# A sandwich block on eight cores: K projected first, three places for score rows, class weights turned by TensorE, other banks for the last FFN tiles

**Trace summary.** How to read it: one execution, slowest core, us unless ns; L and a number is a source line. 1 busy time by engine, 2 the same in 40 slices (tenths; PEclk the granted TensorE clock), 3 DMA queues, 4 the chain that set the end, 5 groups by cost and what they waited for, 6 DMA issues and landing times.

```text
span 772.0 us, 13236 instructions; the slowest of 8 cores (755.5 to 772.0 us)
## 1 busy us (share of the span) xinstructions
PE 574.5 (74%) x4320; PEld 267.4 (35%) x4320; DVE 371.4 (48%) x762; ACT 259.0 (34%) x383; POOL 228.4 (30%) x286
## 2 busy tenths in 40 slices
PE   0098993999999869788974561646886999999842
PEld 0033441444444335353532230312332444444310
DVE  3212220215442213676773363372525688888841
ACT  3035542555453325444343110122121233333320
POOL 1018851874000204221213240525230132222222
PEclk9999996999999969898997685767798999999986
DMA  8986889647642386778678999989999999996221
GB/s 185 172 163 202 208 109 185 172 125 185 133 111 49 74 204 203 250 214 281 200 223 262 241 192 118 178 168 228 153 202 310 187 232 236 237 238 160 80 70 54
DMA packets 151580, 138.91 MB, mean 180 GB/s; under 512 B 120888, under 2 KB 121912, under 8 KB 151004
## 3 DMA queue, kind: packets, MB, share of 16 engines
q1 hardware_dynamic: 133388, 80.78, 48.5%
q0 software_dynamic: 12256, 40.18, 22.8%
q10 hardware_dynamic: 5872, 17.12, 7.8%
HBM read 70.67 MB, written 49.55 MB: 156 GB/s over the span
## 4 chain that ended last, share of the span: by engine, by line
PE 30%; DVE 23%; DMA 22%; issue 9%; SPq 8%; ACT 4%; ACTq 2%; POOL 1%; DVEq 1%; POOLq 0%
PE ps L337 18%; DMA ry<-rt 7%; PE ps L347 6%; DMA pcimg<-rt 4%; DVE stt L490 4%; DVE stt L491 3%; SPq L251 3%; PE ps L429 3%; DMA rk<-pcimg 3%; SPq L244 3%; DVE smx L545 2%; DMA rk<-vimg 2%; DMA simg<-rs 2%; DMA rw<-cimg 2%; DVE smx L540 2%
## 5 line engine op out<-in xcount | busy, mean ns | idle before, releaser
L337 PE MATMUL ps<-ry,rw 128*128 128x512 f16 x960 | 230.5, 397 | 52.1 <-DMA ry<-rt 38.2
L337 PEld LDWEIGHTS ps<-ry,rw 128*128 128x128 f16 x960 | 93.7, 101 | 169.8 <-issue 74.0
L347 PE MATMUL ps<-rw,ry 128*128 128x512 f16 x448 | 114.5, 411 | 16.6 <-ACT rk L690 13.2
L347 PEld LDWEIGHTS ps<-rw,ry 128*128 128x128 f16 x448 | 44.0, 104 | 77.2 <-issue 37.0
L407 PE MATMUL ps<-rk 112*64 112x64 f16 x1024 | 25.5, 206 | 54.3 <-DVE rk L570 22.8
L429 PE MATMUL ps<-rq,rw 128*128 128x512 f16 x256 | 64.6, 398 | 0.0
L429 PE MATMUL ps<-rw 128*128 128x512 f16 x256 | 63.2, 392 | 0.0
L513 DVE CAST rs<-ps 128x896 f16<-128x896 f32 x28 | 30.5, 1091 | 65.8 <-PE ps L366 54.3
L504 DVE RECIPROCAL stt<-stt 128x1 f32<-128x1 f32 x28 | 4.6, 163 | 111.0 <-ACT stt L679 111.0
L892 POOL TENSOR_SCALAR ry<-rx,cst 128x512 f16<-128x512 f32 x32 | 26.2, 820 | 103.7 <-ACT rx L739 103.1
L739 ACT ACTIVATE rx<-ps,cst 128x512 f32<-128x512 f32 x32 | 21.8, 685 | 104.5 <-PE ps L337 64.8
(11 more groups left out here) (88 smaller groups left out, 736.6 us busy)
## 6 DMA issues: line engine op xcount, KB each, us to landing
rx<-xs SPq DMA_DIRECT2D x28, 512.0 KB, 4.5
plimg<-rw ACTq DMA_DIRECT2D x32, 260.0 KB, 4.2
pcimg<-rt ACTq DMA_DIRECT2D x16, 520.0 KB, 5.1
vimg<-rv SPq DMA_DIRECT2D x28, 256.0 KB, 4.0
simg<-rs SPq DMA_DIRECT2D x32, 224.0 KB, 3.3
cimg<-rs SPq DMA_DIRECT2D x16, 448.0 KB, 4.4
rk<-vimg POOLq DMA_DIRECT2D x32, 224.0 KB, 10.8
rk<-vimg SPq DMA_DIRECT2D x32, 224.0 KB, 4.8
```

The lines of the kernel that those rows point to most:

```text
L337: mm = e.matmul(pbank(n), w[:, wof:wof + 128], ry[:, (g % 4) * 4096 + ic * 512:(g % 4) * 4096 + (ic + 1) * 512], start=(ic == 0), stop=(ic ...
L347: mm = e.matmul(pbank(n), ry[:, yo:yo + 128], rw2[:, half * 4096 + ic * 512:half * 4096 + (ic + 1) * 512], start=(ic == 0), stop=(ic == 7))
```

**Timings so far.**

| what | value |
|---|---|
| time, median of 3 runs | 780.03 us (777.95 to 789.93) |
| the profiled execution: its own time | 773.58 us |
| the profiled execution: span of the slowest core, 0 | 772.0 us |
| spans of the other cores | 755.5 to 765.3 us |
| busy: PE / DVE / ACT / POOL | 574.5 / 371.4 / 259.0 / 228.4 us |
| gate chunk, 8 matmuls 128x512 (L337), mean of one matmul | 397 ns |
| class or local product (L407), mean of one matmul 112x64 | 206 ns |
| ScalarE copy of 128x896 out of PSUM (L707), mean | 913 ns |
| VectorE class result 128x1024 (L570), median | 1225 ns |
| granted TensorE clock, 400 to 560 us | 0.70 to 0.77 of full speed |
| share of the 16 DMA engines, 440 to 560 us | 0.97 to 1.18 |

**Computes.**

```python
def _L0_attn_ref(x, qkv_w, qkv_b, out_w, out_b, gate_w, gate_b, pos_bias, scale_embed, if_gain):
    ...
    qkv = x @ qkv_w.T + qkv_b
    ...
    qs = jnp.einsum('bhnd,od->bhno', q, scale_embed)
    for i, o in enumerate(OFFSETS):
        qk = jnp.einsum('bhnd,bhnd->bhn', q, _shift(k, o))
        lg = qk * inv * (1.0 + qs[..., i]) + pos_bias[i][None, :, None]
        lg = jnp.where(pos[None, None, :] >= o, lg, NEG)
        ...
    p = jax.nn.softmax(logits, axis=-1)
    out = jnp.zeros_like(q)
    for i, o in enumerate(OFFSETS):
        out = out + p[..., i][..., None] * _shift(v, o)
    out = out * if_gain[None, :, None, None]
    ...
    return out_flat * gate @ out_w.T + out_b
...
x = x + _layernorm(_L0_attn_ref(_layernorm(x), ...))
x = x + _layernorm(_L0_ffn_ref(_layernorm(x), ...))
```

**Patch.** All K chunks of groups 0 to 2 come first, then V of those groups, then K and Q of the others; the layer norm of tiles 4 to 27 moves to a table of steps, and the first tile is turned before the fourth is loaded. Local score rows have three places instead of two. A class's P comes back as plain rows (two DMAs of 64 rows each), TensorE turns it in sixteen 128x128 transposes into PSUM, ScalarE copies the result to SBUF, and the class product follows one slot later; P rows and turned P have two places each, class V blocks four. The FFN of the last two tiles goes into banks 4 and 5, and 0 and 1.

```diff
+    RP, TP, VP = PB[0:2], PB[2:4], [PB[4] + i * 1024 for i in range(4)]
+    def ffn_bank(o):
+        return {NQ - 2: 4, NQ - 1: 0}.get(o, 6)
+    PARTS = [("k", 0), ("k", 1), ("k", 2), ("v", 0), ("v", 1), ("v", 2)] + [(c, g) for g in range(3, NG) for c in "kq"]
+    first_of = {part: 8 * i for i, part in enumerate(PARTS)}
     def first_phase():
-        for g in range(NG):
-            for i in range(16):
-                yield g, i, 16 * g + i
+        for (c, g), n in first_of.items():
+            for i in range(8):
+                yield c, g, i, n + i
+    stats_at = dict(zip([0, 2, 4, 6, 8, 10, 12, 14, 17, 20, 23, 26, 33, 36, 39, 42, 45, 48, 51, 54, 57, 60, 63, 66],
+                        range(4, 4 * NG)))
...
-    for s_ in range(SLOTS):
-        todo = [("class", s_, 0), ("class", s_, 1)] if s_ < 16 else [("pv", s_ - 16, 0)]
+    for s_ in range(SLOTS + 1):
+        if s_ < 16:
+            todo = [("class", s_, 0), ("class", s_, 1)]
+        else:
+            todo = [("turn", s_ - 16, 0)] * (s_ < SLOTS) + [("pv", s_ - 17, 0)] * (s_ > 16)
...
-                in_=rs[hb * 64:(hb + 1) * 64, (qt % 2) * ROW:(qt % 2 + 1) * ROW]).then_inc(d_s[qt % 2], 16)
+                in_=rs[hb * 64:(hb + 1) * 64, (qt % 3) * ROW:(qt % 3 + 1) * ROW]).then_inc(d_s[qt % 3], 16)
...
-            e.dma_start_transpose(out=sv(rk, PB[s], [64, 16], [1, 64]),
-                                  in_=bass.AP(t["pcimg"], j * 64 * PROW, [[PROW - 1, 64], [1, 2048]])).then_inc(d_pc[s], 16)
+            for k in range(2):
+                e.dma_start(out=sv(rk, RP[u % 2], [1, 2048], p0=k * 64, np_=64),
+                            in_=bass.AP(t["pcimg"], (u * 128 + k * 64) * PROW, [[PROW - 1, 64], [1, 2048]])).then_inc(d_pc[u % 2], 16)
...
         for i in range(3):
             x_load(i)
-        for tt in range(4):
-            x_load(tt + 3)
+        y_turn(0)
+        x_load(3)
+        for tt in range(1, 4):
             y_turn(tt)
+        for tt in range(4, 7):
+            x_load(tt)
...
+        def class_turn(w):
+            m = pair_use["turn", w, 0][0]
+            b = 4 + 2 * (m % 2)
+            pair_free(m)
+            e.wait_ge(d_pc[w % 2], 32 * (w // 2 + 1))
+            for h in range(H):
+                tp = e.transpose(ph[:, b * 1024 + h * 128:b * 1024 + (h + 1) * 128],
+                                 sv(rk, RP[w % 2] + h * 128, [1, 128]), ident[:])
+            tp.then_inc(p_tr, 1)
...
                 feature_chunk(144 + 2 * w, rw0, d_wg, g, o0)
-                class_pv(w)
+                class_turn(w)
                 feature_chunk(145 + 2 * w, rw0, d_wg, g, o0 + 1)
+                if w > 0:
+                    class_pv(w - 1)
...
-                if o > 0:
+                if o == NQ - 1:
+                    e.wait_ge(v_x1, NQ)
+                elif 0 < o < NQ - 2:
                     e.wait_ge(a_fo, o)
-                proj(XT[o % 2], wbig, fbr, 6, p_ff)
+                proj(XT[o % 2], wbig, fbr, ffn_bank(o), p_ff)
...
+        def turn_out(w):
+            m = pair_use["turn", w, 0][0]
+            e.wait_ge(p_tr, w + 1)
+            if w >= 2:
+                e.wait_ge(p_pv, 2 * w - 2)
+            e.copy(rk[:, TP[w % 2]:TP[w % 2] + 2048], ph[:, (4 + 2 * (m % 2)) * 1024:(6 + 2 * (m % 2)) * 1024]).then_inc(e_qk[m % 2], 1)
...
         for c in range(4):
             if c == 1:
-                e.wait_ge(d_x[2], 16)
+                e.wait_ge(d_x[0], 32)
             e.dma_start(out=rw0[:, c * 2048:(c + 1) * 2048], in_=t["wk"].ap()[c]).then_inc(d_wk[c], 16)
-        e.wait_ge(d_yt[1], 32)
+        e.wait_ge(d_yt[1], 16 * 3)
```

More of the change, by code:

```diff
@@ L104, in build_program @@
     d_g1, d_g2, d_wb = sem("d_g1"), sem("d_g2"), sems("d_wb", 2)
-    d_x, d_v, d_s, d_c = sems("d_x", 3), sems("d_v", 2), sems("d_s", 2), sems("d_c", 3)
+    d_x, d_v, d_s, d_c = sems("d_x", 3), sems("d_v", 2), sems("d_s", 3), sems("d_c", 3)
     d_yt, d_xt = sems("d_yt", 2), sems("d_xt", 2)
@@ L108, in build_program @@
     d_scl, d_scc = sem("d_scl"), sem("d_scc")
-    d_pc, d_vc, d_pl, d_vl = sems("d_pc", 6), sems("d_vc", 6), sems("d_pl", 6), sems("d_vl", 6)
+    d_pc, d_vc, d_pl, d_vl = sems("d_pc", 2), sems("d_vc", 4), sems("d_pl", 6), sems("d_vl", 6)
     d_rsl, d_br, d_wbl, d_wol = sem("d_rsl"), sem("d_br"), sem("d_wbl"), sem("d_wol")
@@ L125, in build_program @@
     p_pj, p_qk, p_pv = sem("p_pj"), sem("p_qk"), sem("p_pv")
-    p_op, p_ff = sem("p_op"), sem("p_ff")
+    p_tr, p_op, p_ff = sem("p_tr"), sem("p_op"), sem("p_ff")
     g_zero, g_w, g_gate, g_out = sem("g_zero"), sem("g_w"), sem("g_gate"), sem("g_out")
@@ L146, in build_program @@
     PB = [16384 + i * 2048 for i in range(6)]
+    RP, TP, VP = PB[0:2], PB[2:4], [PB[4] + i * 1024 for i in range(4)]
+    ph = ps.bitcast(F16)
     mxd, Zd, rzd = (smx[:, 16 * i:16 * i + 16] for i in range(3))
@@ L167, in sc, with local_at @@
         return stt_[:, i:i + n]
+    def ffn_bank(o):
+        return {NQ - 2: 4, NQ - 1: 0}.get(o, 6)
     def pbank(n):
         return ps[:, (n % 3) * 512:(n % 3 + 1) * 512]
+    PARTS = [("k", 0), ("k", 1), ("k", 2), ("v", 0), ("v", 1), ("v", 2)] + [(c, g) for g in range(3, NG) for c in "kq"]
+    first_of = {part: 8 * i for i, part in enumerate(PARTS)}
     def first_phase():
-        for g in range(NG):
-            for i in range(16):
-                yield g, i, 16 * g + i
[L180 to L184, removed]
+        for (c, g), n in first_of.items():
[3 more added lines that the diff above has]
+                        range(4, 4 * NG)))
+    def local_at(c, g, i):
+        return 8 * (g - 4) + (i // 2 if c == "k" else 4 + i // 2) if g >= 4 and i % 2 == 1 else None
     SLOTS = 32
@@ L192, in build_program @@
     pair_use, scored = {}, 32
-    for s_ in range(SLOTS):
-        todo = [("class", s_, 0), ("class", s_, 1)] if s_ < 16 else [("pv", s_ - 16, 0)]
+    for s_ in range(SLOTS + 1):
[3 more added lines that the diff above has]
+            todo = [("turn", s_ - 16, 0)] * (s_ < SLOTS) + [("pv", s_ - 17, 0)] * (s_ > 16)
         for use in todo + [("scale", v_, 0) for v_ in softmax_at[s_ + 1]]:
-            scored += use[0] != "pv"
+            scored += use[0] in ("class", "scale")
             pair_use[use] = 32 + len(pair_use), scored
@@ L211, in y_turn @@
             if tt >= 16 and tt % 4 == 0:
-                e.wait_ge(p_pj, 16 * (tt // 4 - 4) + 16)
+                e.wait_ge(p_pj, first_of["v", tt // 4 - 4] + 8)
             e.dma_start_transpose(out=sv(ry, (tt // 4 % 4) * 4096 + (tt % 4) * 128, [512, 8], [1, 128]),
@@ L234, in class_store, with class_rows @@
                         in_=rs[:, (u % 3) * ROW:(u % 3 + 1) * ROW]).then_inc(d_c[u % 3], 16)
[L236 to L239, removed]
+        def class_rows(u):
+            if u < 2:
                 e.wait_ge(p_qk, SCORED)
             else:
-                e.wait_ge(p_pv, j - 5)
+                e.wait_ge(p_tr, u - 1)
             e.wait_ge(d_scc, 16 * (u + 1))
-            e.dma_start_transpose(out=sv(rk, PB[s], [64, 16], [1, 64]),
-                                  in_=bass.AP(t["pcimg"], j * 64 * PROW, [[PROW - 1, 64], [1, 2048]])).then_inc(d_pc[s], 16)
+            for k in range(2):
+                e.dma_start(out=sv(rk, RP[u % 2], [1, 2048], p0=k * 64, np_=64),
+                            in_=bass.AP(t["pcimg"], (u * 128 + k * 64) * PROW, [[PROW - 1, 64], [1, 2048]])).then_inc(d_pc[u % 2], 16)
         def local_block(tt, half):
             j = 2 * tt + half
-            s = (j + 2) % 6
-            e.wait_ge(p_pv, 32 + j - 5)
+            s = j % 6
+            if j < 2:
+                e.wait_ge(p_tr, NU - 1 + j)
+            elif j < 6:
+                e.wait_ge(p_pv, 32)
+            else:
+                e.wait_ge(p_pv, 32 + j - 5)
             e.dma_start_transpose(out=sv(rk, PB[s], [64, 16], [1, 64]),
@@ L268, in sync_program @@
             x_load(i)
-        for tt in range(4):
-            x_load(tt + 3)
+        y_turn(0)
+        x_load(3)
+        for tt in range(1, 4):
             y_turn(tt)
[L272 to L278, removed]
+        for tt in range(4, 7):
+            x_load(tt)
+        for c, g, i, n in first_phase():
+            if n - 1 in stats_at:
+                y_turn(stats_at[n - 1])
+                x_load(stats_at[n - 1] + 3)
+            if c == "v" and i % 2 == 1:
+                v_store(4 * g + i // 2, n)
+            m = local_at(c, g, i)
             if m is not None and m % 2 == 1:
@@ L287, in sync_program @@
             if s == 16:
-                for u in range(2):
-                    class_turn(u, 0)
-                    class_turn(u, 1)
+                class_rows(0)
+                class_rows(1)
             if s >= 16 and s - 14 < NU:
-                class_turn(s - 14, 0)
-                class_turn(s - 14, 1)
+                class_rows(s - 14)
             if s == 24:
@@ L358, in local_scores @@
             if m < 24:
-                e.wait_ge(a_pj, 16 * (3 + qt // 4) + 8 + 4 * c8 + 4)
```

(100 more changed lines are left out.)

**Estimate beforehand.** Where the change acts, TensorE was taken to wait for data rather than for its own work. The terms summed as 780 - 40 - 12 - 10 - 9 = 709 us, with a range of 685 to 742 us.

**After the run.** The kernel now needs 7.1% more time.

| kernel | median | all runs | ratio to before, 95% interval |
|---|---|---|---|
| before | 780.03 us | 777.95 to 789.93 (3) | |
| changed | 840.12 us | 827.95 to 842.67 (3) | 1.0707 [1.0365, 1.1048] |

The change makes the kernel about 7% slower.

What follows compares the result with a forecast made beforehand.

Steps and rivals of the forecast that it cites:

- Sixteen classes take about 110 instead of 150 us: minus 40.: Second half of the slots: removing P's transposing loads shortens sixteen classes from 150 to about 110 us, minus 40 us.
- The first phase gives back 12 us.: First phase: turning tile 0 before more loads, and K first with V work in reserve, returns some 12 us.
- Softmax starts sooner: minus 10.: Local scores: a third place for score rows removes most of a 9.2 us wait, softmax starts sooner; minus 10 us.
- With other banks the last two tiles overlap: minus 9.: End of the kernel: with other banks the last two FFN tiles, 10.1 us apart, overlap; minus 9 us.
- The way to the other side: DMA engines full of stores: plain rows land as late, K first only adds waits; about 780 us; within 2% 0.06.

**Why the prediction was wrong.**

The forecast was 709 us; the kernel before takes 780.03 and the changed one 840.12. The main cause is the class stage, the second half of the 32 slots: it grew from 160.8 to 203.3 us (mean over the cores), and what grew it is not the new work but a wait in GpSimd's program. P rows, turned P and V blocks now share the room that six P-and-V places had, so only four V blocks fit. GpSimd waits for a V place in front of its gate products and gathers, and the place comes free only after the class product, which has moved a slot later. Gate product, tanh, copy of turned P, turn, gate chunk and class product thereby form a ring of 10 us a slot. Whether six V places alone, or the product a slot earlier alone, would have opened it was not tried. Issuing the gate products ahead of the V loads, with no other edit, brought the stage to 170.6 us, the last slots to 5.1 us each and the ratio to before from 1.0707 to 1.0339; in a kernel with the old first phase, moving the gathers ahead as well took the stage from 169.7 to 158.1 us. The second cause is K first: putting back the old order of the first phase, with no other edit, took the ratio to 1.0423. Both mended together gave 0.9977 [0.9926, 1.0029], so the two are the whole loss.

**"Sixteen classes take about 110 instead of 150 us: minus 40."** This step failed, in two ways. (Its sum was also short: sixteen slots at 6.5 to 7 us are 104 to 112, but with the first five at some 10 us, as it said itself, they are 122 to 127.) It added up what the engines do in a slot and took the sum for the slot's length; it did not follow who waits for whose buffer. The busy times were about right: the copy took 1.86 us (2.1 estimated), sixteen transposes 0.89 us at full clock and 1.87 in the ring (at most 3.3), and one of the last slots without the ring 5.1 us (6.5 to 7). The Trainium skill ("TensorE: Matmul & The Clock Gate", section "Part 4: PE-mode transpose") gives about 275 ns for one such transpose within a kernel; the trace agrees with a mean of 280 ns, but sixteen of them overlap to 0.89 us. And it put the stage's 150 us down to the transposing loads, as an average over all classes. With the waits mended the stage takes 158.1 us, and with the old transposing loads and six places 161.5: taking the loads away was worth 3 us at most, and that within the spread of the cores, not 40. In the mended kernel the slots up to about 538 us are bound by the gathers, softmaxes and bias rows, and only the last few by TensorE's own work, 5.1 us a slot; with the transposing loads the last slots took 4.3 us.

**"The first phase gives back 12 us."** Wrong in sign: the last class score came 26 us later in the profiled execution, and 20 us later in the kernel where only GpSimd's gate order was changed. The first wait, for the first turned tiles, did fall, from 37.6 to 32.6 us in the mean over the cores. That twelve tiles were wanted early, and that K would wait for some, was seen; what was not seen is the 2 MB load of V weights at that point. Before, when TensorE had V chunks of the first group to do, all later waits for tiles were 5.9 us in the mean; now they are 27.4, and 10.3 us of waits behind V chunks' evictions came in where the 2 MB of Q weights meet the stores of V. Beside the V weights one transposing load took 37.8 us on the slowest core, and 3.44 us when they were held until tile 11 was turned. That one number, which moves the Q weights later too, took the later tile waits to 11.3 us, the eviction waits to under 1 us and the ratio from 1.0707 to 1.0443; what each of the two loads costs alone is open.

**"Softmax starts sooner: minus 10."** The wait at the local scores did fall, from 9.2 to 2.9 us on the slowest cores. No gain from it shows: with score places and FFN banks alone the class scores began 4 us earlier and ended 2 us later than before.

**"With other banks the last two tiles overlap: minus 9."** Right, in mechanism and size: from the last class part (the start of the last output tile) to the end, 43.2 us in place of 51.6. With score places and banks alone the kernel took 770.65 us against 778.29, about this term.

**The way to the other side**, that plain rows would land as late as transposed blocks, was not what happened: they were issued in at most 1.75 us each and landed in 4.1 us in the median (7.8 for the transposing loads). Its other half, that K first only adds waits at the start, did happen. Of the wait that cost most no sentence of the prediction spoke.

**What to carry to other kernels.**

When buffers get fewer or a consumer moves a step later, write down for each wait on a freed place what stands behind it in that engine's program, and follow it round: if the consumer's next step depends on one of those, the ring's length, not the sum of busy times, is the period (here 10.0 against 5.1 us a slot). Put an instruction that waits for room behind those that others wait for. And before a stage is pulled forward, look at which large loads land there now, because the work that hid them moves away.

**What the runs showed of the hardware that was not expected.**

A transposing load of 256 KB that took 3.44 us took 37.8 us, and held up the plain load issued after it for 28.56 us on its queue, while a 2 MB load from another queue was under way (its two halves landed after 33.5 and 38.7 us on core 4). It was not the same on all cores: 37.8 and 39.3 us on cores 4 and 5, 16.1 to 18.7 on the other six, with the same program. Nor does it belong to those two: in the kernel with only the gate products moved it took 35.2 us on core 1, 26.0 on core 6 and 15.2 to 17.7 on the others. Why some cores have it twice as long was not tried.
